# Splitting all expert weights early in an edge walk, a half every third step

## The diff under test

All 32 halves (16 of W2, 16 of W1) are split in steps 6 to 99, one every third step, the even ones through one pair of staging and parking buffers and the odd ones through another; all are stored to `w_park`. The next half's load is issued before the store, and the sync engine no longer waits for a store to land. The seven splits of turns 52 to 58 are gone; the W1 parts are loaded whole from `w_park` in the late steps.

```diff
-PARKS = 2 * (X + 1)
+PARKS = 4 * X
+PARK_EVERY = 3
...
-        turn(b, park if 2 <= b < PARKS + 2 else keys, b)
+        turn(b, keys, b)
...
-    for n in range(SPLIT_TURNS):
-        turn(s0 + n, split, n)
...
-        w_park = dram("w_park", (X + 1, P, 2, 2, FF), F16)
+        w_park = dram("w_park", (2 * X, P, 2, 2, FF), F16)
...
-        park_s = low_g[:, :, :].rearrange("p a b -> p (a b)")[:, 0:FF].bitcast(F16).rearrange("p (h f) -> p h f", h=2)
+        park_s = [g[:, :, :].rearrange("p a b -> p (a b)")[:, 0:FF].bitcast(F16).rearrange("p (h f) -> p h f", h=2) for g in (low_g, mid_g)]
...
+        def park_step(h):
+            return (h + 2) * PARK_EVERY
+
+        def half_parked(n):
+            h, over = divmod(n, PARK_EVERY)
+            return h - 2 if over == 0 and 0 <= h - 2 < PARKS else None
...
             def store_half(h):
                 sp.wait_ge(park_low, h + 1)
-                sp.dma_start(w_park[h // 2, :, h % 2], park_s[:, :, :]).then_inc(park_out, 16)
-                sp.wait_ge(park_out, (h + 1) * 16)
+                if h + 2 < PARKS:
+                    load_half(h + 2)
+                sp.dma_start(w_park[h // 2, :, h % 2], park_s[h % 2][:, :, :]).then_inc(park_out[h % 2], 16)
...
-                h = t // 2 - 3
-                if t % 2 == 0 and 0 <= h < PARKS:
-                    store_half(h)
-                    if h + 1 < PARKS:
-                        load_half(h + 1)
+                while stored_h < PARKS and park_step(stored_h) + 3 <= 2 * t:
+                    store_half(stored_h)
+                    stored_h += 1
...
-            def load_w1(n, u):
-                sp.dma_start(stage[:, u, :], w1[bass.ds(n, 1), u * P:(u + 1) * P, :].rearrange("e p f -> p (e f)")).then_inc(stage_in[u], 16)
+            def load_w1(n):
+                sp.dma_start(w1_s[:, n, :, :, :], w_park[X + n]).then_inc(w1_in, 16)
...
-            def act_split1(n, u):
-                act.wait_ge(mid_out, 16 * (PAIRS + 1))
-                act.wait_ge(stage_in[u], (n + 1) * 16)
-                act.activation(w1_half(n, u, 0), stage[:, u, :], ACT.Copy, scale=WSCALE).then_inc(high_ready[u], 1)
-
-            def park_hook(b, u):
-                keys_hook(b, u)
-                if u == 1:
-                    act.wait_ge(park_in, (b - 1) * 16)
-                    act.activation(park_s[:, 0, :], stage[:, 0, :], ACT.Copy, scale=WSCALE).then_inc(park_high, 1)
+            def act_park(h):
+                u = h % 2
+                act.wait_ge(park_in[u], (h // 2 + 1) * 16)
+                if h >= 2:
+                    act.wait_ge(park_out[u], h // 2 * 16)
+                act.activation(park_s[u][:, 0, :], stage[:, u, :], ACT.Copy, scale=WSCALE).then_inc(park_high, 1)
...
             def act_late(n):
+                if half_parked(n) is not None:
+                    act_park(half_parked(n))
+                if n == FINAL + 6:
+                    act.wait_ge(mid_out, 16 * (PAIRS + 1))
...
-            def dve_split1(n, u):
-                dve.wait_ge(high_ready[u], n + 1)
-                dve.scalar_tensor_tensor(w1_half(n, u, 1), stage[:, u, :], WSCALE, w1_half(n, u, 0),
-                                         ALU.mult, ALU.subtract).then_inc(low_ready[u], 1)
-
-            def dve_park(b, k):
-                dve.wait_ge(park_high, b - 1)
+            def dve_park(h, k):
+                u = h % 2
+                dve.wait_ge(park_high, h + 1)
...
             def dve_late(n):
+                for k in range(2):
+                    if half_parked(n - 1 - k) is not None:
+                        dve_park(half_parked(n - 1 - k), k)
...
-            for u in range(2):
-                pe.wait_ge(low_ready[u], X - 1)
-            pe.wait_ge(w1_in, 16)
+            pe.wait_ge(w1_in, 16 * X)
```

More of the change, by code:

```diff
@@ L109 @@
 QUERY_TURNS = PAIRS + 3
-SPLIT_TURNS = X - 1
-assert KEY_TURNS + QUERY_TURNS + SPLIT_TURNS + 2 <= J // STEPS
-assert PARKS + 3 <= KEY_TURNS
+assert KEY_TURNS + QUERY_TURNS + 2 <= J // STEPS
+assert (PARKS + 1) * PARK_EVERY <= KEY_TURNS * STEPS
 class Step:
@@ L132, in past, with walk_turns @@
         return not isinstance(self.n, int) or self.n >= least
-def walk_turns(eng, slot, keys, park, queries, split, end_slot=None, late=None):
+def walk_turns(eng, slot, keys, queries, end_slot=None, late=None):
     def turn(b, beside, c):
@@ L151, in walk_turns @@
     for b in range(KEY_TURNS):
-        turn(b, park if 2 <= b < PARKS + 2 else keys, b)
+        turn(b, keys, b)
     for c in range(QUERY_TURNS):
         turn(q0 + c, queries, c)
-    for n in range(SPLIT_TURNS):
-        turn(s0 + n, split, n)
-    for b in range(s0 + SPLIT_TURNS, end):
+    for b in range(s0, end):
         turn(b, None, b)
@@ L461, in queries @@
             return block4(4, tiles, rows)[:, g]
-        def w1_half(n, u, half):
-            return w1_s[:, bass.ds(n, 1), u, half, :].rearrange("p a b -> p (a b)")
+        def park_step(h):
[3 more added lines that the diff above has]
+            return h - 2 if over == 0 and 0 <= h - 2 < PARKS else None
         def mid_there(t):
@@ L540, in build @@
         base_read, mid_out = sem("base_read"), sem("mid_out")
-        park_in, park_high, park_low, park_out = sem("park_in"), sem("park_high"), sem("park_low"), sem("park_out")
+        park_high, park_low = sem("park_high"), sem("park_low")
+        park_in, park_out = [sem(f"park_in{u}") for u in range(2)], [sem(f"park_out{u}") for u in range(2)]
         w1_in, w2_in, b2_in = sem("w1_in"), sem("w2_in"), sem("b2_in")
-        stage_in = [sem(f"stage_in{u}") for u in range(2)]
-        high_ready = [sem(f"high_ready{u}") for u in range(2)]
-        low_ready = [sem(f"low_ready{u}") for u in range(2)]
         den_turn, scaled, z_exp, elu_made, x2_made = (
@@ L683, in load_half @@
                 if e < X:
-                    sp.dma_start(stage[:, 0, :].rearrange("p (f d) -> p f d", d=D),
-                                 w2[e, u * (FF // 2):(u + 1) * (FF // 2), :].rearrange("(f p) d -> p f d", p=P)).then_inc(park_in, 16)
+                    sp.dma_start(stage[:, u, :].rearrange("p (f d) -> p f d", d=D),
+                                 w2[e, u * (FF // 2):(u + 1) * (FF // 2), :].rearrange("(f p) d -> p f d", p=P)).then_inc(park_in[u], 16)
                 else:
-                    sp.dma_start(stage[:, 0, :], w1[X - 1, u * P:(u + 1) * P, :]).then_inc(park_in, 16)
+                    sp.dma_start(stage[:, u, :], w1[e - X, u * P:(u + 1) * P, :]).then_inc(park_in[u], 16)
             def store_half(h):
                 sp.wait_ge(park_low, h + 1)
-                sp.dma_start(w_park[h // 2, :, h % 2], park_s[:, :, :]).then_inc(park_out, 16)
-                sp.wait_ge(park_out, (h + 1) * 16)
+                if h + 2 < PARKS:
+                    load_half(h + 2)
+                sp.dma_start(w_park[h // 2, :, h % 2], park_s[h % 2][:, :, :]).then_inc(park_out[h % 2], 16)
             load_a(0)
             load_half(0)
+            load_half(1)
+            stored_h = 0
             for t in range(1, T):
@@ L727, in _ @@
             load_b(0)
+            for h in range(stored_h, PARKS):
+                store_half(h)
             sp_chunk(0)
@@ L758, in store_xn2 @@
                              acc[:, g * RG:(g + 1) * RG, 0:D]).then_inc(xn2_out[g % 2], 16)
-            def next_w1(n):
-                for u in range(2):
-                    sp.wait_ge(low_ready[u], n)
-                    load_w1(n, u)
             def front_added(g):
@@ L781, in _ @@
             sp_chunk(PAIRS + 1)
-            for u in range(2):
-                load_w1(0, u)
             group_added(0)
+            sp.wait_ge(mid_out, 16 * (PAIRS + 1))
+            load_w1(0)
             front_added(1)
-            next_w1(1)
+            load_w1(1)
             group_added(1)
-            next_w1(2)
+            load_w1(2)
             front_added(2)
-            next_w1(3)
+            load_w1(3)
             group_added(2)
-            next_w1(4)
+            load_w1(4)
             front_added(3)
+            load_w1(5)
             group_added(3)
-            next_w1(5)
+            load_w1(6)
             front_added(4)
-            next_w1(6)
             group_added(4)
-            for u in range(2):
-                sp.wait_ge(low_ready[u], X - 1)
             sp.dma_start(b2_b, b2.rearrange("(a e) d -> a e d", a=1).to_broadcast([P, X, D])).then_inc(b2_in, 16)
@@ L815, in _ @@
             sp.wait_ge(logit_done, T)
-            sp.dma_start(w1_s[:, X - 1, :, :, :], w_park[X]).then_inc(w1_in, 16)
+            load_w1(X - 1)
             load_w2(0)
@@ L1176, in act_late @@
                     act_square(n - FINAL - 6)
-            walk_turns(act, act_slot, keys_hook, park_hook, queries_hook, lambda n, u: act_split1(n, u) if u < 2 else None, None, act_late)
+            walk_turns(act, act_slot, keys_hook, queries_hook, None, act_late)
             def act_std(n):
@@ L1713, in dve_mid @@
                 last.then_inc(mid_ready, 1)
```

(18 more changed lines are left out.)

## What the kernel has to compute

```python
xn = _layernorm(x)                                  # (6250, 256)
x = x + gnn(xn, src, dst) + linear_attention(xn)    # softmax over the edges of each dst, scatter-add
h = gelu(einsum('end,edh->enh', xe, W1) + b1)       # 8 experts, W1 (8, 256, 1024)
y = einsum('enh,ehd->end', h, W2) + b2              # W2 (8, 1024, 256)
out = x + sum of the top-2 experts' y by router weight
```

## Where the time went without the edit

| | |
|---|---|
| three runs | 1821.44 us median, 1813.09 to 1821.85 |
| the profiled execution: its time, its span | 1811.41 us, 1809.7 us |
| TensorE / VectorE / ScalarE / GpSimd busy | 1544.3 / 1252.4 / 1159.9 / 1183.3 us |
| gathers of the walk (L880) | 784, mean 999 ns |
| VectorE busy from 1060 to 1120 us | 53.67 of 60 us |
| GpSimd gathers from 300 to 400 us, from 1060 to 1120 us | 78 in 100 us, 37 in 60 us |
| granted TensorE clock, 1060 to 1120 us | 0.89 of full |

### Profiler output for the unedited kernel

One profiled execution on the slowest core, in us unless ns is written; L12 is line 12 of the kernel. 1 busy time (PEld: TensorE's weight loads), 2 busy tenths in 40 slices (PEclk: granted clock), 3 DMA queues, 4 the chain that ended last, 5 costly groups with the idle time before them and its releaser, 6 DMA issues. The chain is left out here.

```text
span 1809.7 us, 47070 instructions
## 1 busy us (share of the span) xinstructions
PE 1544.3 (85%) x11268; PEld 1274.8 (70%) x11268; DVE 1252.4 (69%) x3683; ACT 1159.9 (64%) x3393; POOL 1183.3 (65%) x1127
## 2 busy tenths in 40 slices
PE   7856778787888898998998777659999999999997
PEld 5634455555656777777776666538888889888886
DVE  7655556656666777888889889887566666666654
ACT  4567677777777776888887899864344444444443
POOL 1077777777777777777777776035666666766665
PEclk9979999999999999999999889759999999999999
DMA  7845565665644555555555666652323332333332
GB/s 228 255 128 144 165 184 166 167 189 161 181 121 128 147 148 154 160 160 158 160 169 178 197 200 210 230 207 46 49 46 52 52 46 45 56 48 50 46 49 37
DMA packets 147159, 240.70 MB, mean 133 GB/s; under 512 B 27174, under 2 KB 112615, under 8 KB 145623
## 3 DMA queue, kind: packets, MB, share of 16 engines
q0 software_dynamic: 61632, 134.85, 32.4%
q1 hardware_dynamic: 85264, 102.86, 17.2%
q10 hardware_dynamic: 6, 0.00, 0.0%
HBM read 182.00 MB, written 55.62 MB: 131 GB/s over the span
## 5 line engine op out<-in xcount | busy, mean ns | idle before, releaser
L880 POOL DMA_INDIRECT w_s<-table,w_s x784 | 783.5, 999 | 259.6 <-issue 231.7
L2200 PE MATMUL bank<-w_s 128*128 128x260 f32 x1952 | 512.4, 408 | 130.8 <-DVE w_s L1622 130.4
L2200 PEld LDWEIGHTS bank<-w_s 128*128 128x128 f32 x1952 | 371.2, 198 | 229.0 <-DVE w_s L1622 168.8
L1080 ACT ACTIVATE w_s<-w_s 128x64 f32 x976 | 260.4, 337 | 67.3 <-ACT w_s L1075 67.1
L2414 PE MATMUL bank<-acc,w_s 128*128 128x256 f16 (+1 forms) x2736 | 291.3, 265 | 0.5 <-DVE acc L2038 0.5
L2437 PE MATMUL bank<-w_s,acc 128*128 x2520 | 284.5, 273 | 7.3 <-DVE acc L2052 2.9
L1622 DVE SCALAR_TENSOR_TENSOR w_s<-w_s 128x256 f32<-128x256 f32 x732 | 272.2, 420 | 17.0 <-ACT w_s L1080 10.4
L2414 PEld LDWEIGHTS bank<-acc,w_s 128*128 x2736 | 253.3, 98 | 30.1 <-issue 1.0
L2437 PEld LDWEIGHTS bank<-w_s,acc 128*128 128x128 f16 x2520 | 245.7, 98 | 37.1 <-issue 8.8
L933 POOL DMA_INDIRECT out<-mid_g,low_g x105 | 172.9, 1647 | 136.9 <-ACT mid_g L1256 92.2
L1087 ACT COPY w_s<-bank 128x512 bf16<-128x512 bf16 x244 | 140.9, 578 | 131.6 <-PE bank L2180 131.0
(11 more groups left out here) (323 smaller groups left out, 2175.6 us busy)
## 6 DMA issues: line engine op xcount, KB each, us to landing
stage<-in_L_ffn_W SPq DMA_DIRECT2D x32, 512.0 KB, 4.9
w_s<-table,w_s POOLq DMA_INDIRECT x784
w_s<-in_x SPq DMA_DIRECT2D x48, 256.0 KB, 3.7
w_s<-xT_d SPq DMA_DIRECT2D x96, 128.0 KB
w_park<-low_g SPq DMA_DIRECT2D x18, 512.0 KB
w_s<-w_park SPq DMA_DIRECT2D x9, 1024.0 KB, 9.3
table<-w_s SPq DMA_DIRECT2D x24, 264.0 KB, 3.2
xn_d<-acc SPq DMA_DIRECT2D x7, 896.0 KB, 5.0
```

The lines of the kernel that those rows point to most:

```text
L880: pool.indirect_dma_start(out=ring[:, u, k, :], out_offset=None, in_=table[:, :], in_offset=bass.IndirectOffsetOnAxis(ap=srcT[:, (q * RING ...
L1080: last = act.activation(m[:, e, 0:GD], rows[:, e, 0:GD], ACT.Copy, scale=m[:, e, GD:HC])
L2200: last = pe.matmul(bank[2 + k.at % 2][:, 0:ROW], hot32[:, k.at % 4, s, :], msg[:, k.at % 2, s, :], start=s == 0, stop=s == SUB - 1)
```

## Forecast, written ahead of the run

The prediction took GpSimd's gathers to pace the early walk and to limit the late gain. Its terms, -8 late, -6.5 when the gathers end and +2 for DMA traffic, gave about -12.5 us: 1809 us, range 1797 to 1821.

## Timing with the edit

The kernel needs nearly the same time, 0.29% more.

Over 20 runs each, the changed kernel takes 1824.58 us (1815.15 to 1830.94) and the kernel before 1818.91 us (1812.94 to 1823.75): ratio 1.0029, 95% interval [1.0017, 1.0041]. It is slower by 5.3 us (0.0029 x 1818.91), where 12.5 us less had been forecast. (The forecast counted from the 1821.44 us of three runs; the 20 runs put the kernel before 2.5 us lower.)

What follows compares the result with a forecast made beforehand.

Steps and rivals of the forecast that it cites:

- Gathers bound the early walk: Early steps: GpSimd's gathers set the pace; VectorE's 122.0 us of waits absorb added splitting of 0.2 us a step at most.
- I price that at 2 us: Early steps: the added stores and loads share the DMA engines with the gathers, costing 2 us.
- The late gain of 14.5 us: Steps 208 to 235: removing the splits returns 8 us there and 6 to 7 us more when the gathers end.
- the same bytes as before: W1 loads: they move unchanged bytes; no cost was put on them.
- The way to the other side: Early gathers: denser parking and 14 MB of added traffic lengthen each by 3%, some 13 us, cancelling the gain, about 1822 us.
- Everything behind the walk is only shifted: After the walk: what follows only moves in time; no gain or loss was counted there.

Runs made afterwards that it cites:

- the late half alone: Kernel before with the seven late W1 splits replaced by seven 1 MB loads of parked halves, early part unchanged: 1811.99 us against 1819.76 us, ratio 0.9956.

## Looking back

### Why the prediction was wrong

The main cause: in the early steps the changed kernel issues the next 512 KB load and a 512 KB store back to back, and the gathers queued beside that megabyte land late. Since the gathers pace the early walk, each such delay moves everything behind it. Making the store land before the next load is issued, and nothing else, took the kernel from 1.0029 of the time before to 0.9986, 7.8 us less, and the start of the 253rd gather from 338.2 back to 331.2 us after the first (327.6 and 330.8 in two traces with the early part unchanged). The two ratios' intervals do not touch; as an estimate from them, 7.8 us is good to some 3 us.

Point by point:

- **Gathers bound the early walk: right.** VectorE waited 113.9 us for gathered rows between 150 and 490 us of the changed kernel, 122.0 before. (The prediction spread the 122.0 us over 77 steps; the stretch has 72, so 1.7 us a step and not 1.6, which changes nothing.) That the 14 added halves cost the engines nothing is not shown: see the 5.5 us below.
- **"I price that at 2 us", the added DMA traffic: the step that failed.** With only the late splits taken out and W1 loaded in their place, the kernel took 0.9956 of the time before, with the whole change 1.0029; so the early half cost 0.0073 x 1818.9 = 13.3 us inside the change, and 17.8 us (interval 13 to 23) when the late splits were put back and it stood by itself. The 2 us were given without a row behind them. What counted was when the transfers were issued: the kernel before waited for each store before the next load, and the change dropped that wait along with adding a second buffer. A wait that looked like lost time of the sync engine had kept the bursts small.
- **Of the 13.3 us, 7.8 us are the overlap; about 5.5 us are not isolated.** The variant whose stores land first still stands at 0.9986 against 0.9956 for the late half alone (the 5.5 us are good to some 4 us, an estimate from the two intervals). Its trace says the same: at the 400th gather, behind the last split, it is 3.3 and 7.3 us later than the two with the early part unchanged, and 5.3 us or more earlier than those that issue load and store together. Whether the denser splitting or the added 14.7 MB of traffic (240.70 to 255.38 MB) takes them, no run tells apart.
- **The late gain of 14.5 us: the mechanism was right, the size about double.** The prediction wanted 8 us back from gathers that no longer wait for VectorE, freed of the splits, and 6.5 us more when the gathers end. Taking the late splits out without the early half saved 8.0 us, and steps 208 to 243 shrank from 142.7 to 135.4 us in the changed kernel. The wait for VectorE in these steps went from 11.5 to 1.5 us, but the wait for landing rows rose from 0.9 to 6.9 us. With the seven 1 MB W1 loads taken out of these steps they took 130.2 us, so 5.2 us of the missing gain was lost beside those loads (GpSimd's landing wait fell from 6.9 to 1.2 us without them), which the prediction had set aside as "the same bytes as before": they are, but 1 MB at once, every other time right behind a 0.9 MB store, rather than mostly half by half as splits finished.
- **The way to the other side named denser parking and 14 MB making every gather 3% longer, 13 us.** The size is that of the early loss, the form is not: the median distance of two gathers is 1.251 us in both kernels, and a few long gaps make most of the loss (in the changed kernel six of over 1.8 us up to the 253rd gather, 7.3 us over the usual 1.25 us each, of 10.6 us). The remedy differs too. With nearly equal traffic (65.20 against 63.44 MB between 150 and 490 us) the variant whose stores land first has a single such gap, of 1.2 us excess.
- **Everything behind the walk is only shifted: right.** 62.9 and 62.6 us from the last step to the first expert matmul.

So the change as made: about -8.0 us late, +7.8 us from the overlap, +5.5 us from the rest of the early half, together +5.3 us. (The terms are differences of the same three ratios, so that they add up proves nothing by itself.)

The Trainium skill, "DMA: Bandwidth & Descriptors", section "Queues, rings and completion order", says that each DMA engine takes turns between the queues that have work for it, a packet at a time. The traces do not contradict it: gathers beside a megabyte of the sync engine's transfers still land, but late (VectorE waited 7.08 us for rows issued next to such a pair, 4.40 us at the same place where the load went out alone). No run shows the turns themselves. The same page's "Rules for kernel authors" advise transfers of 1 MiB and more for the most bandwidth. Over 150 to 490 us the changed kernel moved 187 GB/s on average, but from 186 to 189.9 us, behind one such pair, 308 GB/s with the DMA engines 86% busy: what two large transfers at once cost was the latency of another queue.

### What to carry to other kernels

When small transfers pace a kernel, price the other transfers by how many bytes are in flight at once beside them, not by their share of the traffic, and ask what a wait was keeping apart before dropping it. Look at the longest wait of the pacing engine as well as its mean: the gathers here kept their 1.25 us and lost 7 us in six gaps. And where one engine is relieved, ask which of the pacing engine's other waits, here the landing of its own rows, ends next.

### What the runs showed of the hardware that was not expected

- Gathers of 128 rows went out at a median distance of 1.251 us in four of the seven traces, the kernel before and the changed one among them, and 1.254 us in the other three. Of the 10.6 us that the changed kernel is late at the 253rd gather, 7.3 us are the excess of six gaps.
- Loading the same half in 4 KB rows instead of 1 KB rows did not shorten the delays of the gathers beside it: eight gaps with 8.6 us of excess, against six with 7.3 us, ten with 11.6 and seven with 7.9 in the three traces with 1 KB rows.
- Two executions with the same early program differ by 12.4 us at step 208 of the walk (913.7 and 926.1 us after the first gather), though they agree within 3.2 us at the 253rd gather; one trace of the changed kernel set against one of the kernel before would have put the early loss at 16 us there (930.1 against 913.7).
